# A decoder layer on eight cores: earlier loads of the fully connected and expert weights, a new opening, and another way of combining

### Which function is being tuned?

```python
x = x + attention(layernorm(x), Wq, bq, Wk, bk, Wv, bv, rel_emb)   # 16 heads, 512 tokens, relative bias
x = x + cross(ctx, ctx, layernorm(x), fm_w, fm_b, fc_w, fc_b)      # 120 context tokens

# cross: z = x @ fm_w.T + fm_b per head; features = [exp(z), exp(-z)] for values, keys and queries
attn = softmax(einsum('nqhd,nkhd->nhqk', q, k) / sqrt(512))
out = einsum('nhql,nlhd->nqhd', attn, v).reshape(N, S, 1024) @ fc_w.T + fc_b

# experts: 32 experts x 4 sets, each set picks one token in a group of 32
logits = einsum('bgtd,des->bgtes', layernorm(x) in groups, controller) + tie
perm = (logits == max over the group)
dispatched = einsum('bgtd,bgtes->bgesd', grouped, perm)
inner = relu(einsum('bgesd,desf->bgesf', dispatched, f1) + bias)
y = einsum('bgesf,esfd->bgesd', inner, f2)
x = x + einsum('bgesd,bgtes->bgtd', y, perm)
```

### Which lines change?

In the opening, the first sequence's tokens are normalised and transposed in two halves, all transposes of tokens go through the six banks of scores and probabilities, both first projections go side by side by chunk of the contraction, two tiles of values come ahead of the second sequence's transposes, the identity's load comes behind the first weights, and more warm-up products are run. The fully connected weights and their bias are loaded at the end of self-attention, into the space of the tokens' low parts and the projection weights; two of four pieces are split ahead of cross-attention's first step. In the experts, the first sixteen f1 tiles are loaded when the block begins, the f2 tiles have other homes and come in larger groups, and the outer layer follows the inner layer by three sets instead of one. In combining, ScalarE copies the rows from PSUM and GpSimd adds them, but for five of the last eight outputs, which VectorE adds; the second half of the columns is done in two parts of 128. Cut to its core:

```diff
-            sp.dma_start(ident[:], ident_in).then_inc(ident_loaded, 16)
...
+            sp.dma_start(ident[:], ident_in).then_inc(ident_loaded, 16)
...
+            for kind in "qk":
+                sp.wait_ge(m_full, use_of[kind, CHUNKS - 1] + 1)
+            sp.dma_start(cross.fc[:], w["fc"].rearrange("(r p) n -> p r n", p=P)).then_inc(cross.fc_loaded, 16)
+            sp.dma_start(cross.fcb[:], w["fcb"].partition_broadcast(P)).then_inc(cross.fcb_loaded, 16)
...
-            def turn_tokens(b):
-                pe.wait_ge(normed, T * (b + 1))
+            def turn_tokens(b, ts):
+                pe.wait_ge(normed, T * b + ts[-1] + 1)
                 for k in range(C):
-                    bank = misc(use_of["x", b, k])
-                    for t in range(T):
-                        tr = nc.tensor.transpose(bank[:, t * P:(t + 1) * P], xn[:, b, t, k * P:(k + 1) * P], ident[:])
-                    tr.then_inc(m_full, 1)
-            def tokens_turned(b):
-                for k in (C - 2, C - 1):
-                    freed(pe, use_of["x", b, k])
+                    i = b * C + k
+                    if i >= len(ps_x) and ts[0] == 0:
+                        pe.wait_ge(x_low, i - len(ps_x) + 1)
+                    for t in ts:
+                        tr = nc.tensor.transpose(ps_x[i % len(ps_x)][:, t * P:(t + 1) * P],
+                                                 xn[:, b, t, k * P:(k + 1) * P], ident[:])
+                    if ts[-1] == T - 1:
+                        tr.then_inc(x_turned, 1)
...
+                    if cc < B:
+                        pe.wait_ge(x_low, b * C + k + 1)
...
                 if n >= 3:
                     pe.wait_ge(biased, n - 2)
+                else:
+                    pe.wait_ge(x_low, B * C)
...
-            for _ in range(WARM_UP):
-                nc.tensor.matmul(ps_s[0][:, 0:2 * P], blank[:, 0:P], blank[:], start=True, stop=True)
+            keep_warm(WARM_UP)
             pe.wait_ge(ident_loaded, 16)
-            turn_tokens(0)
-            project("q", 0, range(C))
-            project("k", 0, range(C))
-            for b in range(1, B):
-                turn_tokens(b)
+            turn_tokens(0, range(T // 2))
+            keep_warm(WARM_AGAIN)
+            turn_tokens(0, range(T // 2, T))
+            for k in range(C):
+                project("q", 0, range(k, k + 1))
+                project("k", 0, range(k, k + 1))
             for t in range(V_FIRST):
                 values(0, t, range(C))
+            for b in range(1, B):
+                turn_tokens(b, range(T))
             for n in range(AHEAD):
...
-            statistics(0, 0)
-            normalise(0, 0, xn)
+                    i = b * C + k
+                    dve.wait_ge(x_high, i + 1)
+                    nc.vector.tensor_tensor(xT_low[:, b, k, :], ps_x[i % len(ps_x)][:], xT_high[:, b, k, :].bitcast(F32),
+                                            ALU.subtract).then_inc(x_low, 1)
+            early, later = range(T // 2), range(T // 2, T)
+            statistics(0, 0, early)
+            spread(0, 0, early)
+            statistics(0, 0, later[:1])
+            normalise(0, 0, xn, early)
+            statistics(0, 0, later[1:])
+            spread(0, 0, later)
+            normalise(0, 0, xn, later)
             low_tokens(0)
             for b in range(1, B):
                 statistics(b, b)
-                normalise(b, b, xn)
+                spread(b, b)
             low_part("q", 0)
             low_part("k", 0)
             for b in range(1, B):
-                low_tokens(b)
+                normalise(b, b, xn)
             for t in range(V_FIRST):
                 take_values(0, t)
+            for b in range(1, B):
+                low_tokens(b)
...
+            high_weights(0, 0)
+            high_weights(1, 0)
             act.wait_ge(b_loaded, 32)
             nc.scalar.mul(bq[:], bq[:], SCALE).then_inc(bq_scaled, 1)
-            act.wait_ge(bq_scaled, 1)
-            high_weights(0, 0)
-            high_weights(1, 0)
             take_tokens(0)
             high_values_weights()
...
-            sp.dma_start(fc[:], w["fc"].rearrange("(r p) n -> p r n", p=P)).then_inc(fc_loaded, 16)
-            sp.dma_start(fcb[:], w["fcb"].partition_broadcast(P)).then_inc(fcb_loaded, 16)
...
+            act.wait_ge(fc_loaded, 16)
+            for i in range(FC_FIRST):
+                high_weights(i)
...
+                if n < FC_FIRST:
+                    low_weights(n)
...
-    COMBINED = ((0, 256, 4), (256, 512, 8))
+    COMBINED = ((0, 256, 4), (256, 384, 6), (384, 512, 8))
+    FROM_DVE = (0, 2, 3, 5, 7)
...
+            if i < FIRST_AT:
+                return f1_here[:, i]
+            if i < MORE_AT:
+                return experts.f1_first[:, i - FIRST_AT]
+            return experts.f1_more[:, i - MORE_AT]
...
+                if pair < HOME:
+                    return experts.f2[:, pair]
+                if pair < LAST_AT:
+                    return f2_late[:, (pair - HOME + T) % (B * T)]
+                return experts.f2_last[:, pair - LAST_AT]
+            if pair < LATER["home"][0]:
+                return experts.f2_last[:, F2_PAIRS - LAST_AT + pair]
+            if pair < LATER["more"][0]:
+                return experts.f2[:, pair - LATER["home"][0]]
+            return flat(f1_at(MORE_AT + pair - LATER["more"][0]))
...
+            for i in range(FIRST_AT):
+                sp.dma_start(f1_at(i), w["f1"][i]).then_inc(f1_loaded[2 * i // FIRST_AT], 16)
...
+                for pair in range(HOME + b * T, HOME + (b + 1) * T):
+                    sp.dma_start(f2_at(0, pair), w["f2"][0, pair]).then_inc(f2_late_loaded[b], 16)
...
+            for pair in range(LAST_AT, F2_PAIRS):
+                sp.dma_start(f2_at(0, pair), w["f2"][0, pair]).then_inc(f2_last_loaded, 16)
+            for pair in range(LATER["home"][0]):
+                sp.dma_start(f2_at(1, pair), w["f2"][1, pair]).then_inc(f2_last_loaded, 16)
+            def load_later(name):
+                for pair in LATER[name]:
+                    sp.dma_start(f2_at(1, pair), w["f2"][1, pair]).then_inc(later_loaded[name], 16)
+            sp.wait_ge(y_full, 1)
+            load_later("home")
+            sp.wait_ge(y_full, 2)
+            load_later("home_more")
+            sp.wait_ge(f_full, hidden_at(MORE_AT + len(LATER["more"]) - 1) + 1)
+            load_later("more")
+            def store(n, first, end):
+                sp.dma_start(out_rows[n, :, first:end], x_rows[:, n, first:end]).then_inc(stored, 16)
+            for n in range(TILES):
+                sp.wait_ge(summed, n + 1)
+                store(n, 0, WIDTH)
+            for n in range(TILES):
+                sp.wait_ge(summed, 2 * TILES + sum(m not in FROM_DVE for m in range(n + 1)))
+                if n in FROM_DVE:
+                    sp.wait_ge(added, FROM_DVE.index(n) + 1)
+                store(n, WIDTH, D)
+            sp.wait_ge(stored, 16 * 2 * TILES)
...
+            for i, v in enumerate(outs_by_scalar()):
+                n, first, end = out_of(v)
+                pool.wait_ge(copied, i + 1)
+                sums = x_rows[:, n, first:end]
+                nc.gpsimd.tensor_tensor(sums, sums, sums_out[:, i % TILES, 0:end - first], ALU.add).then_inc(summed, 1)
...
-                if m > 0:
-                    outer_layer(0, m - 1)
-            outer_layer(0, SETS - 1)
+                if m >= OUTER_LAG:
+                    outer_layer(0, m - OUTER_LAG)
+            for m in range(SETS - OUTER_LAG, SETS):
+                outer_layer(0, m)
             for m in range(SETS):
...
-                    if part == 1:
-                        for v in range(i * TILES // PIECES, (i + 1) * TILES // PIECES):
-                            add_sums(v)
-            for v in range(TILES, OUTS):
-                add_sums(v)
...
+            for n in FROM_DVE:
+                v = 2 * TILES + n
+                _, first, end = out_of(v)
+                dve.wait_ge(c_full, v + 1)
+                if v >= Q:
+                    dve.wait_ge(c_free[v % Q], v // Q)
+                sums = x_rows[:, n, first:end]
+                nc.vector.tensor_tensor(sums, sums, upper[:, v % Q, 0:end - first], ALU.add).then_inc(c_free[v % Q], 1)
+                dve.wait_ge(c_free[v % Q], v // Q + 1)
+                dve.sem_inc(added, 1)
...
+            for i, v in enumerate(outs_by_scalar()):
+                _, first, end = out_of(v)
+                act.wait_ge(c_full, v + 1)
+                if i >= TILES:
+                    act.wait_ge(summed, i - TILES + 1)
+                nc.scalar.copy(sums_out[:, i % TILES, 0:end - first], upper[:, v % Q, 0:end - first]
+                               ).then_inc(c_free[v % Q], 1)
+                act.wait_ge(c_free[v % Q], v // Q + 1)
+                act.sem_inc(copied, 1)
```

(124 more changed lines are left out.)

118 lines of the change are left out of this document (49 added, 69 removed).

### Where does the old version spend its time?

The page is one execution under the profiler, slowest core; times in us unless marked ns, Lnnn a source line. Parts: engine busy times, 40 slices in busy tenths (PEclk is TensorE's granted clock), DMA queues, the critical chain, the costliest instruction groups (busy, mean ns, idle before and its releaser), DMA issues. The chain is left out here.

```text
span 501.1 us, 9296 instructions; the slowest of 8 cores (491.6 to 501.1 us)
## 1 busy us (share of the span) xinstructions
PE 435.7 (87%) x3288; PEld 314.1 (63%) x3288; DVE 302.4 (60%) x644; ACT 288.1 (58%) x790; POOL 89.4 (18%) x89
## 2 busy tenths in 40 slices
PE   4759999989998999999885799999999588988864
PEld 3538888666665657595432367777776455877621
DVE  3674558777867687778556635666733747011496
ACT  2422639779777786888556746666651345333540
POOL 1330100012102011010223522443530531000000
PEclk9768899999999999999998789999999979979988
DMA  8528840767186537420016090400000022892204
GB/s 219 138 64 188 221 99 0 170 189 168 39 184 180 125 70 210 106 64 3 0 20 194 9 287 1 169 2 2 2 0 1 21 85 84 219 352 77 72 27 143
DMA packets 33117, 52.66 MB, mean 105 GB/s; under 512 B 5311, under 2 KB 12607, under 8 KB 33071
## 3 DMA queue, kind: packets, MB, share of 16 engines
q1 hardware_dynamic: 33071, 52.06, 39.1%
HBM read 33.17 MB, written 2.10 MB: 70 GB/s over the span
## 5 line engine op out<-in xcount | busy, mean ns | idle before, releaser
L620 ACT ACTIVATE sa_prob<-sa_prob,sa_top 128x512 f32<-128x512 f32 x128 | 92.1, 721 | 50.0 <-DVE sa_top L532 48.9
L532 DVE CUSTOM_DVE_ANT_0 sa_prob<-sa_ps_s,sa_bias 128x512 f32<-128x512 f32 x128 | 85.5, 686 | 22.9 <-PE sa_ps_s L344 12.3
L354 PEld LDWEIGHTS sa_ps_t<-shared_ident,sa_prob 128*128 128x128 f32 x512 | 59.9, 140 | 37.3 <-ACT sa_prob L620 26.8
L354 PE MATMUL sa_ps_t<-shared_ident,sa_prob 128*128 128x128 f32 x512 | 78.1, 276 | 2.7 <-ACT shared_y L470 2.5
L344 PE MATMUL sa_ps_s<-sa_stack 128*128 128x512 f32 x128 | 60.7, 476 | 1.3 <-DVE sa_top L532 1.3
L935 PE MATMUL ca_ps_f<-ca_fc_split,ca_oT 128*128 128x512 f32 x192 | 53.8, 418 | 1.2 <-DVE tokens L1029 1.2
L470 DVE COPY shared_y<-sa_ps_t 128x512 f32<-128x512 f32 x62 | 42.7, 689 | 18.5 <-PE sa_ps_t L354 18.3
L1084 ACT ACTIVATE ca_prob<-ca_ps_s,ca_ntop 128x120 f32<-128x120 f32 x128 | 44.5, 365 | 3.5 <-DVE ca_ntop L1008 3.0
L318 PE MATMUL sa_ps_m<-early_xT_high,sa_w_parts 128*128 128x512 f32 x128 | 40.8, 400 | 5.1 <-DVE sa_split L505 3.6
L841 POOL TENSOR_TENSOR ca_prob<-ca_prob,ca_rtotal 128x480 f32<-128x480 f32 x32 | 34.4, 1079 | 58.3 <-DVE ca_rtotal L1014 58.3
L935 PEld LDWEIGHTS ca_ps_f<-ca_fc_split,ca_oT 128*128 128x128 f32 x192 | 34.6, 192 | 11.8 <-issue 2.7
(11 more groups left out here) (148 smaller groups left out, 769.1 us busy)
## 6 DMA issues: line engine op xcount, KB each, us to landing
sa_stack<-sa_split SPq DMA_DIRECT2D x128, 128.0 KB, 2.4
sa_bias<-in_skewed SPq DMA_DIRECT2D x16, 448.0 KB, 7.8
late_f<-in_f SPq DMA_DIRECT2D x28, 256.0 KB, 5.7
shared_y<-in_f SPq DMA_DIRECT2D x24, 256.0 KB, 5.1
late_f_last<-in_f SPq DMA_DIRECT2D x12, 256.0 KB, 4.5
ca_fc<-in_fc SPq DMA_DIRECT2D x1, 2048.0 KB, 11.9
out<-tokens SPq DMA_DIRECT2D x16, 128.0 KB, 1.9
tokens<-in_x SPq DMA_DIRECT2D x4, 256.0 KB, 4.2
```

What stands on the lines that cost most here:

```text
L354: tr = nc.tensor.transpose(ps_t[m % 3][:, t * P:(t + 1) * P], prob[:, h % PROBS, t, j * P:(j + 1) * P], ident[:])
L532: nc.vector.tensor_tensor_reduce(prob[:, hh % PROBS, t, :], ps_s[n % 3][:], bias[:, h % BIASES, off:off + L], -1.0, -LOWEST, ALU.add, ALU.min,
L620: nc.scalar.activation(tile, tile, ACT.Exp, bias=top[:, n % (2 * T):n % (2 * T) + 1], scale=-1.0, accum_out=total[:, cc, t, a:a + 1]).then ...
```

### How fast was the old version?

| | |
|---|---|
| time, median of 3 runs (lowest to highest) | 502.21 us (500.66 to 503.83) |
| the profiled execution's own time | 502.85 us |
| its span on the slowest core (all eight: 491.6 to 501.1) | 501.1 us |
| TensorE (PE) busy | 435.7 us, 87% |
| VectorE (DVE), ScalarE (ACT), GpSimd (POOL) busy | 302.4, 288.1, 89.4 us |
| PE busy in 10 to 20, 20 to 30, 30 to 40 us | 3.90, 5.68, 8.13 us of 10 |
| PE busy in 260 to 270, 270 to 280 us | 6.28, 7.17 us of 10 |
| PE busy in 60 to 330 us | 248.55 of 270 us |
| PE busy in 470 to 480, 480 to 490, 490 to 501 us | 8.06, 5.63, 5.25 us |

### What was expected?

TensorE, busy 87% of the span, was taken to bound most of the kernel. Gains of 5.5 + 4 + 1.5 + 4 = 15 us from 502.2 gave about 487.5, taken as 488 us; 480 to 495 in eight of ten.

### Did it help?

Faster: a run takes 3.3% less time than it did.

The changed kernel takes 486.15 us (median) beside 502.08 us for the kernel before; the ratio is 0.967, with a 95% interval of 0.963 to 0.972, so the gain is about 16 us. In some runs the cores of one half of the chip, or of both, ran at a lower granted clock than the others; such runs are left out, and where a kernel had no other, the spans of its undisturbed cores are read.

The account below looks back on a forecast made before the run.

Parts of the forecast that it names:

- Opening: Start of the kernel: TensorE's waits for normalised tokens (7.7 us) and a held bank (5.1 us) shrink, net about 5.5 us.
- Halves of the tokens: Opening: normalising in halves lets two of four tiles through early, about 2 us.
- Six banks for the transposes and the values moved ahead: Opening: own banks for transposes, and values before the second sequence's transposes, remove TensorE's 5.1 us bank wait.
- The new wait: Opening: about 1.4 us lost before the first scores, since they share banks with the transposes.
- Cross-attention: Early fully connected weights remove ScalarE's 3.5 us wait and shorten TensorE's 7.8 us wait for query features; 4 us.
- the first stop: Cross-attention: first of TensorE's three stops for query features, 7.8 us together; it goes once the weights are in place.
- Experts' layers: Outer layer's 4.4 us issue wait, read as streamed weights; fewer chained loads and a three-set lag give 1.5 us.
- Combining: VectorE works without a break; moving additions off it and narrowing and sharing the last outputs gives net 4 us.
- eight additions between VectorE's transposes: Combining: these additions of 0.41 us each leave VectorE, saving 3.2 us.
- The narrower, shared last outputs: Combining: the last eight outputs, half as wide and shared with GpSimd, save perhaps 1.3 us more.
- The rival: Inner layer stands for late first sixteen expert tiles (4 MB), GpSimd's sums trail combining; 504 us, no separate chance given.

### Why was the prediction right, and where its terms missed?

The main cause of the gain is the new opening. By itself, on the kernel before, it brings the first tile with its bias from 43.5 to 35.0 us and the mean core's span from 492.3 to 485.7 us, and in the full change the first tile from 43.3 to 35.8 us. The 128 steps that follow take 192.3 us in both kernels, so nearly all of these 7.6 us reach the end. The rest is 3.5 us in the experts' layers, 2.0 us in the combining and 1.7 us in cross-attention. The prediction said 488 us and the kernel took 486.15 us, but part of that is luck: two of its four terms were about 2 us too small, two about 2 us too large, and one of the small ones had the wrong cause. (Its terms sum to 15 us, which gives 487.2 and not 487.5 us; the parts of the opening give 5.7 and those of the combining 4.5 us before its rounding.)

**Opening: forecast 5.5 us, measured 7.6 us.** The mechanism was right and the sizes were small. Halves of the tokens were put at 2 us; the first transposes start 2.6 us earlier. Six banks for the transposes and the values moved ahead, less a new wait for the shared banks, were put at 3.7 us; from the first projection product to the first scores 22.8 us became 18.9 us, 4.0 us before rounding. (The new wait was put at 1.4 us and is 2.0 us.) Not counted at all was the stretch from the first transpose to the first projection product, which lost 0.8 us: before, its transposes stopped 0.55 and 1.5 us for their two banks. What ends last in the middle stretch is VectorE: in the kernel before TensorE stood until VectorE had normalised the second sequence's tokens, four instructions of 5.97 us together, and freed a bank. In the changed kernel TensorE multiplies values meanwhile. With TensorE's and VectorE's old order put back into the changed kernel, that stretch took 21.0 us and the first tile came 2.5 us later. The order is thus more than half of the stretch's gain; no run takes the six banks away alone.

The clock looks like a cause and isn't one. On four cores of the kernel before (1, 2, 4 and 7) TensorE ran the first projections at the lower of two levels (1.2 of 2.4 GHz) until about 24 to 25.5 us, and the 24 products took 8.2 to 8.6 us; on the other four they took 5.8 us, as in the changed kernel. Yet from the first product to the first scores 22.6 to 23.1 us passed on all eight. On core 0 TensorE stood for 7.7 us, up to 14.05 us; the granted clock was 0.50 from 12 to 18 us and 1.00 from 20 us, with only transposes between. The Trainium skill, page "TensorE: Matmul & The Clock Gate", section "Part 1: The HAM clock gate", says that the throttled level is the default and that activity releases it; by that rule, the trace agrees. Warm-up products that raised the clock earlier didn't help either: without the fourteen extra ones the first tile came at 34.7 us, 0.4 to 1.1 us before three runs that have them. They stand in front of the transposes' second half.

One more wait is a price of the change itself. On all eight cores of the changed kernel two tiles of tokens are normalised by 7.6 to 8.9 us, but the first transpose starts only at 10.2 to 10.6 us, when the identity has landed, whose load was put behind the first weights. No run moves it back.

**Cross-attention: forecast 4 us, measured 1.7 us.** The step that failed is that with the first stop the time behind it goes as well. The load's wait did vanish (ScalarE stood 3.5 us for it). But two casts of some 1 us each now stand ahead of ScalarE's first exponentials, and VectorE's subtractions of 1.2 us ahead of the copies that free the token banks. TensorE, which had waited 7.8 us for ScalarE and 2.0 us for VectorE, waits 3.3 and 5.4 us. The load moved early and split early, alone on the kernel before, gave 1.9 us in this stage.

**Experts' layers: forecast 1.5 us, measured 3.5 us, for another reason.** The prediction read three stops of TensorE (4.4 us, put down by the profile to issue, that is to nothing that it shows) as waits for streamed weights. That step failed. They were the wait for ScalarE's evictions, which stood behind four activations in ScalarE's order. With those evictions moved behind the first and second activation, and nothing else changed, all three stops went, and the stage to the first transpose shortened by 5.0 us, to 36.0 us (at full clock, both on one chip). The changed kernel has the same move, with the later outer layer and other loads, and that code needs 37.4 us where its cores had the full clock. At full clock the stage took 40.9 us in the old code, so the gain is 3.5 us there as on the mean core, and the move gives more than the stage's whole change. What remains is likely the outer layer behind the inner one: more of it is left when the last activation is done (6.1 us to the first transpose, beside 2.8 us). That last step is read from traces; no run tried the lag alone.

**Combining: forecast 4 us, measured 2.0 us.** The prediction let eight additions between VectorE's transposes cost 3.2 us. Six of them stood ahead of the last transpose, in pairs of 0.64 us: 1.9 us. Nor did VectorE work without a break, as the prediction had it: its additions stood 1.8 us, mostly for TensorE, in the last eight. The narrower, shared last outputs pay more than the 1.3 us forecast: from the end of the last transpose to the last addition 6.2 us became 2.9 us on core 2. Two things eat part of it. VectorE waits about 1 us ahead of its fifth transpose for ScalarE's evictions, a price of the expert order. And the stores now trail. In the kernel before, the last store was issued as the last addition ended. In the changed kernel the last addition ends at 479.7 us and the last store is issued at 482.3 us (core 2): one queue issues eight stores in 4.5 us, and their data becomes ready within 2.0 us. With the old combining put back into the changed kernel the stretch grew by some 3.3 us, the worth of the new one by itself. The Trainium skill, page "DMA: Bandwidth & Descriptors", section "Issuing engines are not separate DMA queues", says that starting transfers from several engines saves only the sequencer's time to start them. That time is what lies at the end here, and no run here shows what a second queue would save.

The rival had two parts, and neither occurred. The first sixteen expert tiles, loaded when the block begins, don't hold up the inner layer: from the first dispatch to the first activation 34.0 us became 34.1 us. And GpSimd's sums don't trail: on core 2 its last one ends at 479.6 us, VectorE's last addition at 479.7 us.

### What carries over to other kernels?

Before a stop is put down to data, look at the in-order engine whose copy frees the bank, and at what stands ahead of that copy in its program: moving those copies two or three instructions up was worth 5 us of the stage here, more than the stage gained in the whole change. Where one engine stands for another, give it work that is ready (here the values) rather than faster or idle work: half the cores ran the first projections 2.4 us or more faster than the others and had nothing of it, since all stood for VectorE behind them. Compare such stretches over all cores before a cause is read from one. When a load's wait is removed, price the work that depended on it at its new place, and when additions get faster, ask what issues the stores.

### What did the runs show of the hardware that was not expected?

- The granted clock in the experts' inner layer differs between cores of one run. With the second sequence's old order put back into the changed kernel, core 2 had 1.00 and core 0 had 0.81 over most of that stretch; 32 products took 3.8 us at the one and 4.6 us at the other, and the stage 31.3 and 36.4 us. That is 5 us between cores with the same program, as much as the best single edit gave. The windows (busy time of PE, PEld, DVE, ACT, POOL, then granted clock, DMA share, GB/s), core 0 first:

```profile
425.00:433.00 8.00, 8.00 (x62) 7.94 (x60) 0.00 (x0) 2.59 (x8) 0.00 (x0) 0.81 0.01 2
```

and core 2:

```profile
426.00:434.00 8.00, 8.00 (x99) 7.47 (x98) 0.00 (x0) 2.96 (x9) 0.00 (x0) 1.00 0.01 2
```

- One program had two courses of the clock in one run. In the kernel before, behind a stop of 5 to 8 us and the same short bursts of transposes, the granted clock was 1.00 from 19 us on four cores and still 0.50 at 23 us on the four others.
- VectorE normalised two tiles of 128x512 in 0.98 us in the changed kernel (core 0, from 7.66 us, GpSimd idle) and four in 5.97 us in the kernel before (core 0, from 24.01 us, GpSimd busy for nearly all of it): 0.49 and 1.49 us each. That GpSimd's work is the reason is not shown; no run takes it away.
- GpSimd's sum of 128x256 took 0.75 us and that of 128x128 0.46 us, so the halved width did not halve the time.
